# The identity matmul of the residual behind the output product in ten accumulation groups

**Trace summary.** The page is one execution under the profiler, slowest core; times in us unless marked ns, Lnnn a source line. Parts: engine busy times, 40 slices in busy tenths (PEclk is TensorE's granted clock), DMA queues, the critical chain, the costliest instruction groups (busy, mean ns, idle before and its releaser), DMA issues.

```text
span 129.6 us, 3179 instructions; the slowest of 8 cores (129.0 to 130.4 us)
## 1 busy us (share of the span) xinstructions
PE 120.3 (93%) x1151; PEld 77.3 (60%) x1151; DVE 81.4 (63%) x270; ACT 59.3 (46%) x124; POOL 45.0 (35%) x115
## 2 busy tenths in 40 slices
PE   6989999899999998899999999999899999999990
PEld 2356444474445767654766544556356678988980
DVE  0478877789666841479576789677777522345383
ACT  3024514152174475436454238524435845658340
POOL 3484631958600431531111989127003220000000
PEclk9999999999999999999999999999999999999999
DMA  4899649992000000000000000000000000000001
GB/s 87 160 300 310 121 120 341 266 374 118 3 0 5 0 0 3 0 5 0 0 5 0 3 0 5 0 0 0 5 0 5 0 0 0 5 0 0 0 0 43
DMA packets 2928, 7.39 MB, mean 57 GB/s; under 512 B 916, under 2 KB 1889, under 8 KB 2530
## 3 DMA queue, kind: packets, MB, share of 16 engines
q1 hardware_dynamic: 2626, 6.74, 18.0%
q10 hardware_dynamic: 288, 0.46, 1.6%
HBM read 7.07 MB, written 0.13 MB: 56 GB/s over the span
## 4 chain that ended last, share of the span: by engine, by line
PE 77%; DVE 11%; ACT 5%; issue 3%; POOL 2%; ACTq 0%; DVEq 0%; POOLq 0%
PE score L1235 17%; PE big L1042 7%; PE misc L1074 7%; PE score L1017 5%; ACT P L600 3%; PE misc L951 3%; PE misc L955 3%; PE big L1166 3%; PE big L1142 3%; PE misc L1185 3%; PE misc L1097 2%; PE big L1061 2%; PE score L955 2%; PE misc L990 2%; PE misc L965 2%
## 5 line engine op out<-in xcount | busy, mean ns | idle before, releaser
L1235 PE MATMUL score<-oneb 128*128 128x512 bf16 x107 | 32.8, 412 | 1.0 <-POOL oneb L516 1.0
L447 POOL TENSOR_TENSOR rs<-mv,mhalf 128x1 f32<-128x1 f32 (+1 forms) x18 | 9.9, 551 | 50.3 <-DVE mv L759 50.3
L810 DVE TENSOR_REDUCE mhl<-score 128x4 bf16<-128x308 f32 (+1 forms) x40 | 21.4, 556 | 6.9 <-PE score L1017 6.5
L600 ACT ACTIVATE P<-big 128x1024 f32<-128x1024 f32 (+1 forms) x16 | 15.8, 1019 | 17.2 <-PE big L1061 17.2
L1235 PEld LDWEIGHTS score<-oneb 128*128 128x128 bf16 x107 | 10.7, 106 | 10.1 <-issue 5.2
L559 ACT ACTIVATE hT<-misc,tab 128x128 f32<-128x128 f32 x16 | 7.2, 457 | 17.5 <-PE misc L965 12.8
L1074 PE MATMUL misc<-P,Vp 77*32 77x128 f32 (+1 forms) x320 | 12.4, 278 | 1.3 <-ACT P L600 1.1
L756 DVE BATCH_NORM_STATS2 bst<-misc 128x6 f32<-128x128 f32 x14 | 4.2, 297 | 13.7 <-PE misc L955 8.8
L1074 PEld LDWEIGHTS misc<-P,Vp 77*32 77x32 f32 (+1 forms) x320 | 7.7, 109 | 5.0 <-ACT P L600 3.7
L490 POOL TENSOR_TENSOR GW<-W,G 128x128 f32<-128x128 f32 x22 | 9.6, 458 | 0.2 <-DVE G L726 0.2
L772 DVE TENSOR_SCALAR xn<-xs,mv,rs 128x128 f32<-128x128 f32 x16 | 6.1, 378 | 3.3 <-POOL rs L447 3.3
(11 more groups left out here) (183 smaller groups left out, 236.6 us busy)
## 6 DMA issues: line engine op xcount, KB each, us to landing
WS<-in_ws SPq DMA_DIRECT2D x1, 1536.0 KB, 11.5
W<-in_w SPq DMA_DIRECT2D x1, 1472.0 KB, 22.0
W<-in_w SPq DMA_DIRECT2D x1, 1152.0 KB, 19.4
W<-in_w SPq DMA_DIRECT2D x1, 768.0 KB, 15.0
W<-in_w ACTq DMA_DIRECT2D x1, 320.0 KB, 6.7
W<-in_w SPq DMA_DIRECT2D x1, 320.0 KB, 7.5
gb<-in_gb SPq DMA_DIRECT2D x1, 320.0 KB, 13.0
xb<-in_xb SPq DMA_DIRECT2D x1, 320.0 KB, 16.8
```

The lines of the kernel that those rows point to most:

```text
L447: g.tensor_tensor(rs[0:t, o, s:s + 1], mv[0:t, o, s, 1:2], mhalf[0:t], ALU.pow).then_inc(rstd[s], 1)
L600: nc.scalar.activation(P[s][0:kw, 8 * half:8 * half + 8, :].rearrange("p (g h) q -> p g (h q)", g=4), big[0:kw, :, 2 * half * T:2 * (half ...
L810: v.tensor_reduce(mhl[:, s, 32 * g:32 * g + 4], at(item)[:, 0:4 * kw].rearrange("p (h k) -> p h k", h=4), AX, ALU.max).then_inc(free(item), 1)
L1235: mm(score[:, turn % NB, :].rearrange("p (h k) -> p h k", h=8), oneb[:], oneb[:, 0:64].unsqueeze(1).broadcast_to([128, 8, 64]), start=True ...
```

**Starting point.**

| what | value |
|---|---|
| time, median of 3 runs | 131.59 us (131.34 to 132.46) |
| the profiled execution's own time | 133.08 us |
| its span on the slowest core | 130.4 us |
| TensorE matmul busy | 119.2 us, 91% |
| of that, `keep_warm` (L1235) | 31.4 us in 107 matmuls |
| VectorE, ScalarE, GpSimd busy | 80.8, 59.3, 45.0 us |
| granted TensorE clock, of full speed | 1.0 (0.996 to 1.0 over the cores) |

**Task.**

```python
x = x + g_msa * self_out                 # layer 0; self_out = attention @ attn_out_W
x = x + g_x * cross                      # cross = attention @ co_W
...
return x_q + (out @ Wp + bp)             # layer 1
...
x = x + h * gate_msa                     # layer 2; h = mha(q, k, v) @ self_o_w + self_o_b
x = x + h                                # h = mha(q, k, v) @ cross_o_w + cross_o_b
```

**Modification.** In the ten attention outputs the output product now opens the accumulation group and the residual closes it. The waits go with their matmuls: for the heads (`heads_back`) and the gated weight in front of the first, for the bias (`bias_added`) in front of the second. The semaphore that tells VectorE that the tile is full is now raised by the residual. The two MLP outputs keep the residual in front.

```diff
-            def residual(st, s):
+            def residual(st, s, start=True):
 
                 if st in BIASED:
                     pe.wait_ge(bias_added[s], turn_of(POOL_ORDER, ("xb", st, s), 2))
-                mm(at((st, "y", s))[:, 0:D], ident, xs[:, s, :], start=True, stop=False, skip_group_check=True)
+                return mm(at((st, "y", s))[:, 0:D], ident, xs[:, s, :], start=start, stop=not start, skip_group_check=True)
...
                 take(item)
-                residual(f"o{a}", s)
                 pe.wait_ge(heads_back[s], a + 1)
                 if A["gate"]:
                     pe.wait_ge(gw_done[s], turn_of(POOL_ORDER, ("gw", [n for n, *_ in GATED].index(A["o"]), s), 2))
                 w = GW[:, s, GW_AT[A["o"]], :] if A["gate"] else wblk(A["o"])
-                give(item, mm(o, oT[:, s, :], w, start=False, stop=True, skip_group_check=True))
+                mm(o, oT[:, s, :], w, start=True, stop=False, skip_group_check=True)
+                give(item, residual(f"o{a}", s, start=False))
```

**Outcome.** Slower: a run takes 1.8% more time than it did.

The changed kernel is slower: 134.36 us against 132.03 us (medians of 4 runs each; three of those of before are the ones behind its 131.59 us, and the fourth took 132.53), ratio 1.0175, 95% interval 1.0136 to 1.0214.

What follows compares the result with a forecast made beforehand. TensorE was taken to bound the kernel where the change acts. Local delays of 1.5 us, two thirds reaching the end, gave +1.0 us on 131.6 us, forecast as 132.5 us, range 131.5 to 133.3.

Steps and rivals of the forecast that it cites:

- what is hidden, and where: In the ten attention outputs: the residual ran while VectorE turned the heads; swapping costs nothing in three, TensorE time in seven.
- the sum of the local delays: Over the seven late outputs: once 0.35, four times 0.22 to 0.25, twice 0.1 to 0.2, together 1.5 us of TensorE time.
- The 0.22 us of an output: In o2:y:1: the residual, started at 70.34, would add about 0.22 us behind the product, which starts at 70.56.
- the 0.35 of the forecast: The largest single delay among the seven late outputs, put at 0.35 us; for o4:y:1 the range was 0.3 to 0.38 us.
- two thirds to reach the end, +1.0 us: Later TensorE waits absorb some of the 1.5 us; as most chains start at TensorE, two thirds reach the end, +1.0 us.
- TensorE's 9% of idle time: Strongest way to no loss: delays fall into TensorE's other idle time and waits behind the norms; time stays at 131.6 us.

**Why the prediction failed.**

The forecast was 132.5 us, 1.0 us more than the kernel before by its 131.59 us and rounded down, with a range from 131.5 to 133.3; 134.36 us were measured, against 132.03 before. The main cause of the slowdown is the one that was forecast, and it weighs more. In seven of the ten outputs TensorE reaches the output before VectorE has finished the transposed heads. Before, it computed the residual in that time; now it idles up to 0.54 us for them and computes the residual afterwards. The stretch from the first to the last attention output (from the start of VectorE's statistics of the one to that of the other) grew from 74.57 to 76.18 us (+1.61), on every core alike. With the old order but the wait for the heads put ahead of both matmuls, it grew by 1.5 us all the same; with the swap made only where the heads come early, by nothing (ratio 0.999).

**Right: what is hidden, and where.** The forecast named three outputs of ten at which the order is free, because the heads come before TensorE does, and seven at which it costs. The swap in the three alone left the stretch at 74.57 us, in the seven alone gave the whole 1.6 us.

**Nearly right: the sum of the local delays.** It was put at 1.5 us. The seven add 0.24, 0.22, 0.27, 0.29, 0.24, 0.16 and 0.29, in all 1.71 us from heads to statistics. The 0.22 us of an output had been read off as the distance from the residual's start to the product's in the old order; with the change the two starts are 0.29 to 0.30 us apart in all seven (103.10 to 103.39 in the last output). The forecast also let the product start as soon after the heads as before, 0.06 us in the last output (102.14 to 102.20); it took 0.15 us (102.95 to 103.10). That output still lost 0.29 us and not the 0.35 of the forecast.

**The step that failed: "two thirds to reach the end, +1.0 us".** No row stood behind that share. Of the 1.71 us, 1.61 arrived, 94%. The stretches between one output's statistics and the next output's heads have the same length to 0.01 us before and after, with one exception of 0.09 us behind o1:y:1. TensorE's 9% of idle time is no reserve: waits such as 0.22 us for the copy of `xs` and 0.33 us for `hT` appear unchanged in both traces, since they end chains that TensorE itself starts, and the whole schedule shifts by the delay. With the swap in only the four late outputs of sample 1 the stretch grew by 0.9 us of a local 1.04 us, and the rest is the same 0.09 us behind the same output. Not every delay passes in full, though: with four unread matmuls put in front of an output whose heads were ready, the statistics came 0.77 us later and the next heads only 0.44.

**Missed: what lies outside the spans.** The time rose by 2.3 us, and in a repetition by 2.7 us, while the median of the cores' spans rose by 1.7 us. The forecast put at nothing what a longer program does to the time less the slowest core's span. That was 1.7 to 2.1 us in 30 of 33 executions of the kernel before and 2.3 to 3.3 us, median 3.0, in the ten of the changed one. The cause is open. It needs no swap: with the old order and the wait put first it was 2.1 to 3.5 us in four executions, with the old order and 1.7 us of fillers 2.5 and 3.1 us in two. With the swap in four outputs, 0.9 us longer, it was 2.1 us in the median. So it seems to go with the length of the program, which is not shown.

The measured 134.36 us lie 1.9 us above the forecast of 132.5. The pass-through, with the sum that was a little short, makes 0.6 of them (1.61 against 1.0), what lies outside the stretch about 0.7 (2.33 - 1.61), the kernel before itself 0.4 (132.03 - 131.59, by its fourth run), and the rounding 0.1. Full pass-through alone would have given 131.59 + 1.6 = 133.2 us, inside the forecast's range, and either of the other two takes it out. They would have done so together even with the pass-through as forecast (131.59 + 1.0 + 0.7 + 0.4 = 133.7 us).

The rule behind the loss is plain in the rows of the last output: the product's matmul waits for the heads at 103.10, and the residual, whose operands were ready (before, it started 0.32 us ahead of the heads), starts only at 103.39. The Trainium skill, "TensorE: Matmul & The Clock Gate", section "The mechanism", states that matmuls start and end in strict program order, without reordering; the trace agrees.

The same page of the Trainium skill, section "Step-by-step: what each phase is for", says that TensorE may load the next stationary operand while the running matmul is still busy. The trace agrees for the residual, whose load starts at 103.28 during the product of 103.10. Across the wait nothing of the kind is seen: with the wait put ahead of the residual in the old order, the load of its identity matrix, in use since the first output, stands at 103.22, 0.07 us after the heads (103.15).

**What to carry to other kernels.**

On an in-order engine, put the work whose operands are ready in front of a wait, not behind it, even if it belongs to the same accumulation group: here that is worth 0.16 to 0.29 us at each output where the wait is real, and nothing where it isn't. Which of the two holds is read from the end of the producer against the start of the first matmul. Whether a local delay reaches the end is read by comparing the stretches between such points; where the waits behind it end chains that the delayed engine starts, count all of it (here 1.61 of 1.71 us). A chain that was started ahead of the delay can take some of it up, as behind the four fillers (0.33 of 0.77 us).

**What the runs showed that was not expected.**

- The part of the time outside the slowest core's span isn't constant: about 2.0 us before, about 3.0 us with the change (medians), and from 1.8 to 3.3 us with the swap in the seven late outputs, in four executions whose times agree within 0.6 us (134.0 to 134.6).
- The same seven late outputs fall in two kinds with the change: 0.82 us from heads to statistics in the gated ones (o1, o3), 0.87 us in the ungated ones (o2, o4). With the old order and the wait for the heads put first it is 0.87 us in o1 and 0.82 in o2, o3 and o4. In both kernels the faster ones have a second wait, already met, between the wait for the heads and the first matmul: for the gated weight in the one, for the bias in the other. With it the first matmul starts 0.10 us after the heads, without it 0.15. What the second wait does was not tried by itself.
